# Gated linear attention in steps of three batches, with the keys' and the output's product turned round

### Which function is being tuned?

```python
x = x + attn_a(layernorm(x))                 # 16 batches, one independent of the other
x = x + ffn(layernorm(x)); x = x + attn_b(layernorm(x)); x = x + ffn(layernorm(x))

def attn_a(h):                               # heads H = 4, slots M = 64, GK = 16, GV = 32
    q, k, v = short_conv(h @ Wq), short_conv(h @ Wk), short_conv(h @ Wv)   # 4 taps, silu
    q, k = rope(q, k)
    s = clip(h @ Ws, -32, 32)
    z = cumlogsumexp(s)                      # over the tokens
    ok[t] = sum_(j<=t) (q[t].k[j]) exp(s[j] - z[t])          # keys: T x M a head
    qv = softmax(ok)
    ov[t] = sum_(j<=t) (qv[t].exp(s[j] - z[t])) v[j]         # output: T x GV a head
    o = ov * rsqrt(mean(ov * ov) + EPS) * gnorm_w * silu(h @ Wg)
    return o @ Wo
```

### Which lines change?

The gate, the output projection and the residual of a batch move into the step after the one that makes its output; a step now has three batches a, b and c, and there is one more step at the edges. The key product and the output product are turned round: the exponentials (64 columns) or values (32 columns) are now stationary, the score blocks move (256 and 128 columns), and each head's result lands on its own partitions of the bank, slots or features on the partitions. ScalarE copies these results to SBUF, and TensorE transposes them back (four and two transposes). The key scores of the first two heads come ahead of the output product, those of the third between it and its transposes. The diff, cut to its core:

```diff
@@ -195,7 +195,7 @@
             sgt=2, rotd=1, qc=1, rs=1, qkr=1, clip=2, E=1, A=GH, Am=GH, Z=1, rz=1, ok=1, okz=1, mx=1, okm=1, ek=1,
-            sm=1, smr=1, qv=1, pv=1, tE=1, tP=1, tv=1, ET=1, pT=1, vt=1, Bt=GH, Bm=GH, o=1, oc=1, sq=1, ss=1, sv=1,
+            sm=1, smr=1, qv=1, pv=1, tE=1, tP=1, tv=1, ET=1, pT=1, vt=1, Bt=GH, Bm=GH, o=3, oc=1, sq=1, okt=2, ss=1, sv=1,
             orstd=1, o1=1, o2=1, o3=1, oT=1, oTs=1, y=1, x=1).items()}
@@ -246,12 +246,13 @@
-            step(None, 0, 1)
+            step(None, None, 0, 1)
+            step(None, 0, 1, 0)
             with eng.Fori(0, B // 2 - 1) as i:
-                for r in range(2):
-                    step(i * 2 + r, i * 2 + (r + 1), r)
-            step(B - 2, B - 1, 0)
-            step(B - 1, None, 1)
+                for k in range(2):
+                    step(i * 2 + k, i * 2 + (k + 1), i * 2 + (k + 2), 1 - k)
+            step(B - 2, B - 1, None, 1)
+            step(B - 1, None, None, 0)
@@ -277,7 +278,7 @@
                 dve.wait_ge(G["rz"].sem, G["rz"].at(b, 1))
-                nc.vector.tensor_tensor(g_ok[:], ps[4][:], g_rzs[r], ALU.mult).then_inc(G["okz"].sem, 1)
+                nc.vector.tensor_tensor(g_ok[:], ps[5][:], g_rzs[r], ALU.mult).then_inc(G["okz"].sem, 1)
                 dve.wait_ge(G["okz"].sem, G["okz"].at(b, 1))
@@ -338,8 +339,8 @@
             def squares(b):
-                dve.wait_ge(G["o"].sem, G["o"].at(b, 1))
-                nc.vector.tensor_copy(g_o[:], ps[6][:, 0:T]).then_inc(G["oc"].sem, 1)
+                dve.wait_ge(G["o"].sem, G["o"].at(b, 3))
+                nc.vector.tensor_copy(g_o[:], ps[6][:, T:2 * T]).then_inc(G["oc"].sem, 1)
                 dve.wait_ge(G["oc"].sem, G["oc"].at(b, 1))
@@ -361,10 +362,14 @@
-            def step(b, c, r):
-                q, second, first = 1 - r, b is not None, c is not None
+            def step(a, b, c, r):
+                q, tail, second, first = 1 - r, a is not None, b is not None, c is not None
+                if tail:
+                    gate(a, q)
                 if first:
                     layer_norm(c)
+                if tail:
+                    residual(a)
                 if second:
@@ -383,24 +388,19 @@
                         mask_values(b, h)
+                if first:
+                    for h in range(3):
+                        mask_keys(c, q, h)
                 if second:
...
                 if first:
-                    for h in range(2):
-                        mask_keys(c, q, h)
-                if second:
-                    gate(b, r)
-                if first:
-                    for h in range(2, GH):
-                        mask_keys(c, q, h)
+                    mask_keys(c, q, 3)
                     sums(c, q)
-                if second:
-                    residual(b)
...
         def gla_gpsimd(pool):
-            def step(b, c, r):
+            def step(a, b, c, r):
                 if c is not None:
@@ -419,11 +419,16 @@
         def gla_scalar(act):
-            def step(b, c, r):
-                q, second, first = 1 - r, b is not None, c is not None
+            def step(a, b, c, r):
+                q, tail, second, first = 1 - r, a is not None, b is not None, c is not None
                 if second:
...
                     nc.scalar.copy(g_ET[:], ps[5][:]).then_inc(G["ET"].sem, 1)
+                    act.wait_ge(G["okt"].sem, G["okt"].at(b, 1))
+                    nc.scalar.copy(g_sc[:], ps[4][:]).then_inc(G["okt"].sem, 1)
+                if tail:
+                    act.wait_ge(G["oT"].sem, G["oT"].at(a, 1))
+                    nc.scalar.copy(g_oT[:], ps[7][:, 0:T]).then_inc(G["oTs"].sem, 1)
                 if first:
@@ -448,8 +453,8 @@
                 if second:
-                    act.wait_ge(G["oT"].sem, G["oT"].at(b, 1))
-                    nc.scalar.copy(g_oT[:], ps[7][:, 0:T]).then_inc(G["oTs"].sem, 1)
+                    act.wait_ge(G["o"].sem, G["o"].at(b, 1))
+                    nc.scalar.copy(g_sq[:], ps[6][:, 0:T]).then_inc(G["o"].sem, 1)
@@ -471,13 +476,24 @@
                 turn(ps[5], E).then_inc(G["tE"].sem, 1)
-                for h in range(GH):
-                    pe.wait_ge(G["Am"].sem, G["Am"].at(b, h + 1))
-                    A_, e = g_As[r][h], h * GM
-                    nc.tensor.matmul(ps[4][:, e:e + GM], A_[:, 0:P], E[:, e:e + GM], start=True, stop=True)
-                    nc.tensor.matmul(ps[4][:, T + e:T + e + GM], A_[:, P:T], E[:, e:e + GM], start=True, stop=False)
-                    ins = nc.tensor.matmul(ps[4][:, T + e:T + e + GM], A_[:, T:CAUSAL], E[:, T + e:T + e + GM],
-                                           start=False, stop=True)
+                pe.wait_ge(G["Am"].sem, G["Am"].at(b, GH))
+                for g in range(GH // 2):
+                    for h in (2 * g, 2 * g + 1):
+                        rows, e = slice(GM * (h % 2), GM * (h % 2) + GM), h * GM
+                        nc.tensor.matmul(ps[4][rows, g * T:(g + 1) * T], E[:, e:e + GM], g_As[r][h][:, 0:T], start=True, stop=True)
+                    for h in (2 * g, 2 * g + 1):
+                        rows, e = slice(GM * (h % 2), GM * (h % 2) + GM), h * GM
+                        ins = nc.tensor.matmul(ps[4][rows, g * T + P:(g + 1) * T], E[:, T + e:T + e + GM], g_As[r][h][:, T:CAUSAL],
+                                               start=False, stop=True, skip_group_check=True)
+                ins.then_inc(G["okt"].sem, 1)
+
+            def turn_keys(b):
+                pe.wait_ge(G["ET"].sem, G["ET"].at(b, 1))
+                pe.wait_ge(G["okt"].sem, G["okt"].at(b, 2))
+                for t in range(TB):
+                    for g in range(GH // 2):
+                        ins = nc.tensor.transpose(ps[5][:, t * T + g * P:t * T + (g + 1) * P],
+                                                  g_sc[:, g * T + t * P:g * T + (t + 1) * P], ident[:])
                 ins.then_inc(G["ok"].sem, 1)
@@ -536,13 +552,20 @@
                 pe.wait_ge(G["vt"].sem, G["vt"].at(b, 1))
+                pe.wait_ge(G["Bm"].sem, G["Bm"].at(b, GH))
                 for h in range(GH):
-                    pe.wait_ge(G["Bm"].sem, G["Bm"].at(b, h + 1))
                     a, v = h * CAUSAL, h * GV
-                    nc.tensor.matmul(ps[6][:, v:v + GV], g_B[:, a:a + P], g_vs[r][:, v:v + GV], start=True, stop=True)
-                    nc.tensor.matmul(ps[6][:, P + v:P + v + GV], g_B[:, a + P:a + T], g_vs[r][:, v:v + GV], start=True, stop=False)
-                    ins = nc.tensor.matmul(ps[6][:, P + v:P + v + GV], g_B[:, a + T:a + CAUSAL], g_vs[r][:, P + v:P + v + GV],
-                                           start=False, stop=True)
+                    nc.tensor.matmul(ps[6][v:v + GV, 0:T], g_vs[r][:, v:v + GV], g_B[:, a:a + T], start=True, stop=True)
+                for h in range(GH):
+                    a, v = h * CAUSAL, h * GV
+                    ins = nc.tensor.matmul(ps[6][v:v + GV, P:T], g_vs[r][:, P + v:P + v + GV], g_B[:, a + T:a + CAUSAL],
+                                           start=False, stop=True, skip_group_check=True)
+                ins.then_inc(G["o"].sem, 1)
+
+            def turn_out(b):
+                pe.wait_ge(G["o"].sem, G["o"].at(b, 2))
+                for t in range(TB):
+                    ins = nc.tensor.transpose(ps[6][:, T + t * P:T + (t + 1) * P], g_sq[:, t * P:(t + 1) * P], ident[:])
                 ins.then_inc(G["o"].sem, 1)
@@ -553,23 +576,32 @@
-            def project_out(b):
+            def turn_gated(b):
                 pe.wait_ge(G["o3"].sem, G["o3"].at(b, 1))
...
                 ins.then_inc(G["oT"].sem, 1)
+
+            def project_out(b):
                 pe.wait_ge(G["oTs"].sem, G["oTs"].at(b, 1))
-            def step(b, c, r):
-                q, second, first = 1 - r, b is not None, c is not None
+            def step(a, b, c, r):
+                q, tail, second, first = 1 - r, a is not None, b is not None, c is not None
                 if second:
                     read_keys(b, r)
+                if tail:
+                    turn_gated(a)
                 if first:
                     turn_x(c)
+                if tail:
+                    project_out(a)
+                if second:
+                    turn_keys(b)
+                if first:
                     project(c)
@@ -583,13 +615,16 @@
                     turn_v(c)
+                    for h in range(2):
+                        keys(c, h)
                 if second:
...
                 if first:
-                    for h in range(GH):
-                        keys(c, h)
+                    keys(c, 2)
                 if second:
-                    project_out(b)
+                    turn_out(b)
+                if first:
+                    keys(c, 3)
```

### What did one profiled run look like?

One profiled execution on the slowest core, in us unless ns is written; L12 is line 12 of the kernel. 1 busy time (PEld: TensorE's weight loads), 2 busy tenths in 40 slices (PEclk: granted clock), 3 DMA queues, 4 the chain that ended last, 5 costly groups with the idle time before them and its releaser, 6 DMA issues.

```text
span 1941.9 us, 40698 instructions
## 1 busy us (share of the span) xinstructions
PE 1583.4 (82%) x12340; PEld 1020.1 (53%) x12341; DVE 1124.9 (58%) x3020; ACT 713.9 (37%) x1476; POOL 578.5 (30%) x1059
## 2 busy tenths in 40 slices
PE   3889888988745888888589589999998887887498
PEld 2777777777632444444357345555544444443276
DVE  2665656566626778775224355556666777775243
ACT  0111111111103655555234024444445555656143
POOL 1000101010023455552224322222223455543244
PEclk9677676767656989897689669999989988989599
DMA  6000000000014334331122343333343333340122
GB/s 193 1 0 0 0 0 0 0 0 0 1 43 96 76 90 96 82 90 38 36 79 80 100 88 74 82 81 74 83 85 86 89 83 84 91 95 21 60 76 56
DMA packets 125180, 116.80 MB, mean 60 GB/s; under 512 B 17255, under 2 KB 107885, under 8 KB 125028
## 3 DMA queue, kind: packets, MB, share of 16 engines
q1 hardware_dynamic: 119396, 102.28, 22.9%
q0 software_dynamic: 5632, 12.63, 1.9%
HBM read 61.06 MB, written 53.65 MB: 59 GB/s over the span
## 4 chain that ended last, share of the span: by engine, by line
PE 44%; DVE 11%; issue 7%; SPq 3%; DMA 3%; POOL 2%; ACT 1%; DVEq 0%; POOLq 0%; ACTq 0%
PE ps L1294 5%; PE ps L1600 4%; PE ps L1614 3%; PE ps L1298 3%; PE ps L1243 3%; PE ps L1238 3%; PE ps L1314 3%; DVE g_e L713 2%; PE ps L1211 2%; DVE a_nm L713 2%; PE ps L1328 2%; PE ps L1605 2%; PE ps L1250 2%; PE ps L1245 1%; PE ps L1212 1%
## 5 line engine op out<-in xcount | busy, mean ns | idle before, releaser
L1118 ACT ACTIVATE a_P<-ps 128x512 f32<-128x512 f32 (+1 forms) x384 | 215.4, 565 | 268.2 <-PE ps L1265 145.7
L713 DVE TENSOR_REDUCE a_nm<-ps 128x2 f32<-128x512 f32 x256 | 168.8, 682 | 77.5 <-PE ps L1250 73.2
L717 DVE TENSOR_REDUCE g_e<-ps 128x3 f32<-128x384 f32 x256 | 138.3, 555 | 121.9 <-PE ps L1253 120.2
L713 DVE TENSOR_REDUCE g_e<-ps 128x2 f32<-128x512 f32 x256 | 168.7, 682 | 55.7 <-PE ps L1250 54.5
L1243 PE MATMUL ps<-a_ks,a_qs 54*128 54x256 bf16 x384 | 108.4, 298 | 76.8 <-DVE a_nm L713 38.4
L919 POOL TENSOR_SCALAR a_ve<-a_mv 128x2 f32<-128x2 f32 x112 | 24.6, 219 | 385.8 <-DVE a_mv L658 380.3
L1243 PEld LDWEIGHTS ps<-a_ks,a_qs 54*128 54x128 bf16 x384 | 35.7, 95 | 159.0 <-DVE a_nm L713 67.5
L1258 PE MATMUL ps<-a_qs,a_ks 57*128 57x256 bf16 x384 | 108.6, 294 | 2.4 <-ACT a_P L1118 1.2
L1250 PE MATMUL ps<-a_ks,a_qs 54*128 54x256 bf16 x384 | 108.1, 297 | 0.0
L414 POOL TENSOR_SCALAR g_sv<-g_ss 128x8 f32<-128x8 f32 x16 | 3.1, 197 | 351.4 <-DVE g_ss L346 351.4
L1265 PE MATMUL ps<-a_qs,a_ks 57*128 57x256 bf16 x384 | 107.2, 290 | 0.0
(11 more groups left out here) (326 smaller groups left out, 5030.3 us busy)
## 6 DMA issues: line engine op xcount, KB each, us to landing
qk_parts<-a_pt SPq DMA_DIRECT2D x192, 96.0 KB, 2.3
qk_parts<-a_pt SPq DMA_DIRECT2D x288, 64.0 KB, 2.1
a_qs<-qk_parts SPq DMA_DIRECT2D x72, 192.0 KB, 3.8
a_ks<-qk_parts SPq DMA_DIRECT2D x72, 192.0 KB, 4.4
g_A<-row_sorted SPq DMA_DIRECT2D x40, 128.5 KB
g_B<-row_sorted SPq DMA_DIRECT2D x40, 128.5 KB
g_wc<-qk_parts SPq DMA_DIRECT2D x24, 192.0 KB, 3.7
g_cw<-qk_parts SPq DMA_DIRECT2D x24, 192.0 KB, 4.2
```

What stands on the lines that cost most here:

```text
L713: nc.vector.tensor_reduce(a_nms[r % 2].rearrange("p (t h) -> p t h", t=TB)[:, :, slot(h)], ps[h % 2][:].rearrange("p (t c) -> p t c", t=TB ...
L717: nc.vector.tensor_reduce(a_m3s[r % 2][:, 3 * slot(h):3 * slot(h) + 3], ps[h % 2][:, 0:CAUSAL].rearrange("p (t c) -> p t c", c=P), AXX, AL ...
L1118: nc.scalar.activation(a_P[h % NP][:, 0:W], ps[2 + h % 2][:, 0:W], ACT.Exp).then_inc(S["PT"].sem, 1)
```

### What were the times without the change?

| | us |
|---|---|
| kernel, median of 3 runs | 1938.79 |
| the profiled execution, its own time | 1943.8 |
| its span | 1941.9 |
| TensorE busy, whole span | 1583.4 (82%) |
| VectorE busy, whole span | 1124.9 (58%) |
| this stage, 101 to 155 us: TensorE / VectorE busy of 54 | 47.00 / 33.85 |
| the same, 209 to 263 us | 48.87 / 30.93 |
| a causal mask of the key scores (line 327), mean | 0.55 |
| a head's key product, three matmuls (lines 477 to 479), spacing in one step | 1.28 |
| the twelve convolution matmuls of that step (line 500), clock 0.75 in 215.4 to 222 us | 6.98 |

### Did it help?

The kernel now needs 2.6% less time.

The changed kernel takes 1888.41 us (median of 4 runs, 1880.26 to 1896.19) beside 1937.94 us for the kernel before: 49.5 us less, a ratio of 0.9742 with a 95% interval of 0.9707 to 0.9777. The forecast was 1906 us with a range of 1882 to 1938.

What follows compares the result with a forecast made beforehand. The prediction took a ring from one VectorE reciprocal to the next to set each step: 2.7 us x 15 steps = 40 us saved, less some 5 for the extra edge step and 2 for the clock, giving 1906 us, range 1882 to 1938.

Steps and rivals of the forecast that it cites:

- 2.7 us earlier: Tail of each step: the reciprocal starts at 234.0 instead of 236.71 us, 2.7 us earlier, 40 us over 15 steps.
- The output product was put at 1.6 us: Within the tail: the turned output product takes 1.6 us, between 0.7 and 2.6, its matmuls running partly together.
- even: Reciprocal to projections: the gate's 1.3 us comes in, residual 0.4 and about 0.7 for keys leave; 8.5 us as before.
- This step of the forecast: In the head: the copy and turn of the key product fit in TensorE's wait for layer norm.
- The turned key product: In the head: the key product no longer ends after the normalized x, about 0.7 us; its copy and turn fit a wait.
- a later rise: TensorE's granted clock: rising later, it gives back some 2 us of the 40 us gain.
- The forecast's rival: Projections: TensorE keeps the 0.5 clock throughout, steps 0.5 us longer than before, kernel about 1947 us; chance of slower 0.13.
- The edges: Ends of the gated linear attention stage: the extra edge step gives back some 5 us.

### Why the forecast of 1906 us was right in direction and range, and which of its steps missed

The forecast was 32 us less; measured were 49.5 us less (1937.94 to 1888.41 us, ratio 0.9742, 0.9707 to 0.9777), inside the stated range of 1882 to 1938.

**The main cause.** The step of this stage is a ring through VectorE's reciprocal. Its tail, from the rotary sum to the reciprocal, fell from 8.77 to 5.69 us in the mean. That is 46.1 us less over the 15 steps, whose whole length fell by 47.5 us; of the other stretches the head took 15.2 us more and that of the projections 16.6 less. It took two changes together. The gate, with its wait for the power on GpSimd, left the tail: with it put back ahead of the last mask, all else turned and reordered, the tail is 9.33 us and the kernel 1923.07 us beside 1940.01. And the output product shrank from 2.7 to 0.8 us, because four heads write to different partitions and run at once (their first matmuls start within 0.05 us): the same eight matmuls aimed at the same 32 partitions took 2.69 us, the tail 7.60 us and the kernel 1922.99 us beside 1940.01. Alone, neither half shortened the tail. With the new order and the old products it was 8.68 us: the old output product still filled 2.8 us of it in six of the 15 steps, and 3.2 to 4.2 us in the nine where the clock fell within it. With the turned products in the old order it was 9.74 us, with the gate still in it. These two kernels took 8.8 and 11.7 us off the 15 steps, together 20.5, in the other stretches; both halves at once take 47.5. The forecast put both halves into one term for the tail, and did not say that either alone would give so little. The clock itself is not what shortened the tail: before, the tails took 8.72 to 8.82 us whether the clock stood at half for 4.2 or for 6.0 us of them.

**The tail, "2.7 us earlier": right in mechanism, too small in size.** It was 3.08 us, about 6 us more over the 15 steps. The output product was put at 1.6 us, halfway between one by one and fully together; it took 0.8. The pair of key heads in the trace before, 768 moved columns in 0.93 us, pointed the right way, and I hedged it: in the changed kernel the third head alone, 384 columns, took 0.91 us (212.72 to 213.63). For the output product the factor between the same partitions and four groups is 3.4 (2.69 and 0.79 us). That product of 0.8 us starts right behind the first two key scores and leaves TensorE free for the rest of them.

**The head, put at 8.5 us as before ("even"): wrong.** The head is the stretch from the reciprocal to the projections. This step of the forecast failed: the copy and the transposes back of the key product were to fit into TensorE's wait for layer norm. The copy does. The transposes were put behind the transpose of x and the output projection, so they stand between the normalized x and the projections, at the half clock: 0.86 us (224.63 to 225.49). The head grew from 8.44 to 9.45 us, 15.2 us over the 15 steps. With the key product left as before, and so without these transposes, the head is 8.67 us. The copy ended at 218.14 us and TensorE was idle from 217.5 to 220.55, so the transposes would have fit there, ahead of those of the gated output; no run placed them so. The price of the turn is here not the copy (0.58 us, 217.56 to 218.14, in TensorE's wait) but the way back to tokens on partitions.

**The turned key product: not needed.** The forecast let it cost nothing and, in the head, end about 0.7 us earlier. With the key product as before, the kernel takes 1890.89 us beside 1945.16, ratio 0.9698 (0.9635 to 0.9761), no slower than the change, and the 15 steps are 5.4 us shorter (420.2 and 425.6 us). TensorE has room for 12 matmuls there: it sits idle for 2.5 us after them, until the gated output is ready. With the key matmuls that share a half of the partitions issued behind each other, the key product took 2.2 us instead of 1.5, and the steps stayed at 28.38 us.

**The clock, of which a later rise was to give back some 2 us: the sign was wrong.** From the first projection to silu a step takes 8.13 us instead of 9.23, 16.6 us less over 15 steps, with the same matmuls in it. Before, in the step from 204 to 237 us of the trace, the granted clock was at 0.50 through the head, full again 6.0 us after the projections had started, and back at 0.50 in the tail, at 232.4 us. After, it stood at half for 0.01 us of the tail in the mean. In the step shown it fell in the wait of the head, at 192.9 us, and was full 3.5 us after the projections had started; in five of the 15 steps it stood at half for the first 3.3 to 3.5 us of the head as well. In the mean of the 15 steps it stood at half for 4.19 us of this stretch before and for 2.07 us after. With the order alone the output matmuls started 0.22 us apart at a clock of 1.00 and 0.43 us at 0.50. Taking a factor of two from that, half of the difference, 1.06 us a step, is an estimate of what the clock gave; the stretch became 1.10 us shorter. Over 50 to 470 us the mean granted clock rose from 0.71 to 0.88. The forecast's rival, a clock low through all of the projections and 1947 us, did not come; by its own figures (6.98 us at a mean of 0.75) and the same factor the convolution products would take about 10.5 us at half the clock and not 10.2, an estimate too. The forecast weighed TensorE's longer pause alone; it left out that the tail and, in ten of the 15 steps, the key product would now run at the full clock. No run held the clock still, so what sets the moment at which it falls and rises is open: in the changed kernel the stretch takes 7.4, 7.9 and 8.8 us in turn, with the clock at half for 0.6, 1.6 and 3.5 us of it.

**The edges, put at 5 us for the extra edge step: no such cost shows.** From the last reciprocal of the stage to its last residual it was 32.1 us before and is 30.7 us after, and the first reciprocal starts at 46.2 us instead of 47.7.

**The sum.** Against the forecast the tail gave 6.1 us more, the clock 18.6 more and the edges 7.9 more, and the head took 15.2 more: 17.4 us less in all, about the distance from 1906 to 1888 us. The misses of the head and of the clock nearly cancel, and that is luck.

### What carries over to other kernels?

Where an engine ring sets the step, ask of each reordering what would hold the same stretch next: here moving the gate without shortening the output product gave 8.8 us and shortening it without moving the gate 11.7, hardly any of it in the tail, and both together gave 47.5. Turning round a product with a narrow moved side, with each head on its own partitions, paid here where the product stood on that ring; the same trick on the key product, which had idle time behind it, brought transposes into the ring and no gain. It follows, though no run tried it, that the transposes of such a turn belong into a wait, ahead of the operand that everybody waits for, and not behind it.

### What did the runs show of the hardware?

Eight float32 matmuls of 32 weight columns, two on each of four groups of 32 partitions, moved 1536 columns in 0.79 us in each of the 15 steps of the changed kernel. In the step shown the first matmuls of all four heads start within 0.05 us (from 211.93 us). The same eight matmuls aimed at one group of 32 partitions took 2.69 us in each of the 15 steps, and only one starts in the first 0.05 us (from 193.66 us). With each head's two parts behind each other, on four groups, the eight took 0.82 us (212.59 to 213.41).

In the run of the order alone, with the old products, the clock fell while TensorE was busy: from 1.00 to 0.50 at 193.94 us of the trace, in the middle of the twelve output matmuls, with TensorE busy for 12.00 of the 12 us from 192 to 204, and for 12.61 of the 13.70 us at the full clock before the fall (180.3 to 194.0). The product took 4.1 us in that step, against 2.79 in the six steps whose clock was full through it; these tails took 7.5 us and the other nine up to 9.6. With the turned output product aimed at the same partitions, which took 2.69 us, the clock stood at 1.00 through all 15 tails, and they took 7.6 us.
